# The opening expert tile by halves, and wider idle matmuls through the routing

### Which function is being tuned?

```python
def attn(x, ...):                       # x here is layernorm(x)
    u = x @ W_in + b_in
    gate = sigmoid(x @ W_gate + b_gate)
    h_t = h_{t-1} @ A + u_t @ Bm        # scan over 2048 positions
    return ((hs @ C.T + u @ D.T) * gate) @ W_out + b_out

def ffn(x, router_w, expert_fc, expert_proj):     # x here is layernorm(x)
    probs = softmax(x @ router_w.T)               # 8 experts
    mask = one_hot(argmax(probs), 8)              # one expert per token
    h = square(relu(x @ expert_fc[e]))            # 256 -> 1024
    return sum_e mask[e] * (h @ expert_proj[e].T) # 1024 -> 256

x = x + attn(layernorm(x))    # x: 2 x 2048 x 256
x = x + ffn(layernorm(x))
```

### What does the change do?

The two fetches of the first tile count on semaphores of their own. Normalising, turning, the copy of the high part and the subtraction for the low part are done for rows 0 to 127 behind the first fetch and for rows 128 to 255 behind the second. The two halves are turned into two banks (`bank[4]` and `bank[3]`). Idle matmuls are now 512 columns wide, `ones_r` against the first expert's weights in the rounded type; there are more of them, at other places, and the last 18 are issued ahead of the wait for `ids` and not behind it.

```diff
+        def half_x(h):
+            return bank[4 - h][:, :].rearrange("p (k h c) -> p k h c", h=2, c=P)[:, :, h, :]
...
-            for h in range(2):
+            for h, done in ((0, s_in0), (1, s_in)):
                 pool.indirect_dma_start(fetched[:, h, :], None, scratch[:, :],
-                                        bass.IndirectOffsetOnAxis(ap=ids[:, h:h + 1], axis=0)).then_inc(s_in, 16)
+                                        bass.IndirectOffsetOnAxis(ap=ids[:, h:h + 1], axis=0)).then_inc(done, 16)
...
             act.wait_ge(s_ids, 1)
+            def high_half(h, turned, done):
+                act.wait_ge(turned, 1)
+                act.copy(xe_h[:, :, h * P:(h + 1) * P], half_x(h)).then_inc(done, 1)
+
+            high_half(0, s_xet0, s_xeh0)
+            act.wait_ge(s_in0, 16)
             keep(0)
-            high_x(0)
+            high_half(1, s_xet, s_xeh)
...
+            pe.wait_ge(s_const, 13)
+            pe.wait_ge(s_wsh, PIECES)
             def idle(count):
                 for _ in range(count):
-                    one(bank[5][:, 0:P], ones[:], ones[:])
-
-            idle(8)
-            for n in range(2, R_COUNT - 1, 2):
+                    one(bank[5][:, :], ones_r[:], wh[0][:, 0:512])
+
+            idle(10)
+            for n in range(1, R_COUNT):
                 pe.wait_ge(s_rt, n)
-                idle(3)
-            pe.wait_ge(s_const, 13)
+                idle(2 if n < R_COUNT - 1 else 1)
             pe.wait_ge(s_rt, R_COUNT)
...
             last.then_inc(s_cnt, 1)
-
-
+            idle(2)
             pe.wait_ge(s_tot, 1)
...
-            for n in range(2, 10, 2):
+            for n, count in ((1, 3), (6, 2), (7, 2), (8, 2), (9, 2)):
                 pe.wait_ge(s_rt, R_COUNT + n)
-                idle(3)
+                idle(count)
+            pe.wait_ge(s_pos, 1)
+            idle(4)
             for r in range(NR):
                 for n, step in enumerate(HOT):
                     if r == step.start:
+                        idle((0, 2, 6, 0, 0)[n])
                         pe.wait_ge(s_hot, n + 1)
...
+            idle(18)
             pe.wait_ge(s_ids, 1)
-
-
-            idle(16)
             pe.sem_inc(s_pj, 1)
-            turn_x(0)
+            for h, ready, done in ((0, s_xe0, s_xet0), (1, s_xe, s_xet)):
+                pe.wait_ge(ready, 1)
+                for k in range(KC):
+                    last = pe.transpose(half_x(h)[:, k, :], xe[:, h, k * P:(k + 1) * P], ident[:])
+                last.then_inc(done, 1)
+                idle(3)
...
-            prepare(0)
-            low_x(0)
+            for h, landed, done in ((0, s_in0, s_xe0), (1, s_in, s_xe)):
+                dve.wait_ge(landed, 16)
+                dve.tensor_scalar(xe[:, h, :], fetched[:, h, 0:D], fetched[:, h, CM:CM + 1],
+                                  fetched[:, h, CS:CS + 1], ALU.add, ALU.mult).then_inc(done, 1)
+            for h, ready, done in ((0, s_xeh0, s_xel0), (1, s_xeh, s_xel)):
+                dve.wait_ge(ready, 1)
+                dve.tensor_tensor(xe_l[:, :, h * P:(h + 1) * P], half_x(h),
+                                  xe_h[:, :, h * P:(h + 1) * P].bitcast(F32), ALU.subtract).then_inc(done, 1)
```

More of the change, by code:

```diff
@@ L245, in ssm_moe_kernel @@
         s_in = sem("s_in")
+        s_in0 = sem("s_in0")
+        s_xe0 = sem("s_xe0")
+        s_xet0 = sem("s_xet0")
+        s_xeh0 = sem("s_xeh0")
+        s_xel0 = sem("s_xel0")
         s_xe = sem("s_xe")
@@ L497, in _ @@
             run_tiles(first, end)
-            pool.wait_ge(s_in, end * 32 + 64)
+            pool.wait_ge(s_in, end * 32 + 48)
             pool.wait_ge(s_out, end * 32 + 32)
@@ L670, in keep @@
             def keep(t):
-                act.wait_ge(s_in, t * 32 + 32)
+                act.wait_ge(s_in, t * 32 + 16)
                 act.copy(kept[:, bass.ds(t % 2, 1), :, :].rearrange("p o h d -> p (o h) d"),
@@ L1252, in prepare @@
             def prepare(t):
-                dve.wait_ge(s_in, t * 32 + 32)
+                dve.wait_ge(s_in, t * 32 + 16)
                 for h in range(2):
```

### What does the profiler show before the change?

One profiled execution on the slowest core, in us unless ns is written; L12 is line 12 of the kernel. 1 busy time (PEld: TensorE's weight loads), 2 busy tenths in 40 slices (PEclk: granted clock), 3 DMA queues, 4 the chain that ended last, 5 costly groups with the idle time before them and its releaser, 6 DMA issues.

```text
span 417.7 us, 8947 instructions
## 1 busy us (share of the span) xinstructions
PE 389.8 (93%) x2939; PEld 360.4 (86%) x2939; DVE 263.7 (63%) x552; ACT 219.8 (53%) x429; POOL 231.0 (55%) x241
## 2 busy tenths in 40 slices
PE   3979999999999668899999999999999999999994
PEld 2748788867777667899999999999999999999994
DVE  4869665336777874366676565666766566667662
ACT  2465754524343322565755756645854764585442
POOL 6093486514334224457684686774585576468444
PEclk9999999989999986899999999999999999999998
DMA  7930000000112550116162135161154116100221
GB/s 235 362 157 2 2 2 1 2 0 0 53 55 104 192 220 15 39 32 234 47 200 92 32 119 169 30 230 49 47 136 167 30 39 232 50 26 28 59 53 39
DMA packets 13766, 37.39 MB, mean 90 GB/s; under 512 B 2604, under 2 KB 8111, under 8 KB 11696
## 3 DMA queue, kind: packets, MB, share of 16 engines
q1 hardware_dynamic: 9312, 26.81, 18.0%
q0 software_dynamic: 4064, 10.20, 9.0%
q10 hardware_dynamic: 368, 0.08, 0.1%
HBM read 28.53 MB, written 9.60 MB: 91 GB/s over the span
## 4 chain that ended last, share of the span: by engine, by line
PE 86%; DVE 6%; ACT 3%; issue 2%; POOL 1%; DMA 1%; ACTq 0%; DVEq 0%; POOLq 0%
PE bank L744 24%; PE bank L745 22%; PE bank L746 22%; PE bank L749 9%; PE bank L968 2%; PE bank L826 2%; DVE xn L1046 1%; PE bank L791 1%; PE bank L959 1%; PE bank L883 1%; DMA ab_t_s<-ab_t_dram 1%; PE bank L824 1%; POOL xt_l L413 1%; DVE wh L1243 1%; ACT L520 1%
## 5 line engine op out<-in xcount | busy, mean ns | idle before, releaser
L744 PE MATMUL bank<-xe_h,wl 128*128 128x256 f32 x320 | 90.8, 284 | 1.5 <-DVE xe_l L1262 1.4
L744 PE MATMUL bank<-wh,hid_l 128*128 128x256 f32 x320 | 92.1, 288 | 0.0
L746 PE MATMUL bank<-xe_h,wh 128*128 128x256 f32 x320 | 90.6, 283 | 0.0
L745 PE MATMUL bank<-xe_l,wh 128*128 128x256 f32 x320 | 90.6, 283 | 0.0
L746 PE MATMUL bank<-wh,hid_h 128*128 128x256 f32 x320 | 90.5, 283 | 0.0
L745 PE MATMUL bank<-wl,hid_h 128*128 128x256 f32 x320 | 90.5, 283 | 0.0
L691 ACT ACTIVATE gate<-bank 128x512 f32<-128x512 f32 x80 | 47.6, 596 | 70.1 <-PE bank L746 70.1
L1269 DVE SCALAR_TENSOR_TENSOR bank<-bank,gate 128x512 f32<-128x512 f32 x80 | 55.9, 699 | 35.7 <-ACT gate L691 35.3
L379 POOL TENSOR_TENSOR wl<-wraw,wh 128x1024 fp32r<-128x1024 f32 x28 | 67.0, 2418 | 1.3 <-ACT wh L683 1.1
L744 PEld LDWEIGHTS bank<-xe_h,wl 128*128 128x128 f32 x320 | 61.4, 192 | 1.9 <-DVE xe_l L1262 1.6
L746 PEld LDWEIGHTS bank<-xe_h,wh 128*128 128x128 f32 x320 | 61.4, 192 | 0.0
(11 more groups left out here) (182 smaller groups left out, 728.8 us busy)
## 6 DMA issues: line engine op xcount, KB each, us to landing
wraw<-fc_dram SPq DMA_DIRECT2D x8, 1024.0 KB, 4.9
wraw<-proj_dram SPq DMA_DIRECT2D x8, 1024.0 KB, 5.0
x_rows<-rows SPq DMA_DIRECT2D x4, 1064.0 KB, 4.3
rows<-x_in_dram SPq DMA_DIRECT2D x6, 512.0 KB, 8.6
rows<-x_in_dram SPq DMA_DIRECT2D x4, 256.0 KB, 4.1
fetched<-x_rows,id_in POOLq DMA_INDIRECT x42, 2.9
out_dram<-gate,id_out POOLq DMA_INDIRECT x40
place_s<-place_dram SPq DMA_DIRECT2D x1, 264.0 KB, 6.6
```

Of the source, the lines that this page charges most:

```text
L744: pe.matmul(dst, lhs[1], rhs[0], start=start, stop=False)
L745: pe.matmul(dst, lhs[0], rhs[1], start=False, stop=False)
L746: return pe.matmul(dst, lhs[0], rhs[0], start=False, stop=stop)
```

### How long did it take before?

| | |
|---|---|
| time, median of 3 runs (lowest to highest) | 418.24 us (415.94 to 420.71) |
| profiled execution, its own time / span | 419.4 us / 417.7 us |
| TensorE busy, mean granted clock | 389.8 us (93%), 0.976 |
| chain that ended last, shares | TensorE 86%, VectorE 6%, ScalarE 3% |
| last mixer matmul to first expert matmul | 140 to 172.3 us |
| steps of the choice on VectorE, one after the other | 0.45 us apart |
| last step of the choice (`onehot`) ends / first matmul of the count, behind idle matmuls, starts | 148.24 / 148.82 us |
| matmuls of 256 columns in the expert stage, one after the other at full clock | 0.12 us apart |
| the two fetches of the first tile are issued | 164.41 and 165.81 us |

### What was expected?

The prediction took one chain from the routing on (VectorE's routing steps, slot matmuls, ids, first tile's gather and split, then TensorE) to set the end; 1.9 + 0.5 + 0.9 + 1.0 = 4.3 us gained gave 413.9 us, range 411.8 to 417.3.

### Faster or slower?

Run time stayed within half a per cent, down by 0.44%.

The changed kernel takes 416.45 us (median of 19 runs, 413.45 to 419.14), the kernel before 417.96 us in the same comparison (19 runs, 415.88 to 420.73). The ratio is 0.9956, interval 0.9935 to 0.9977: about 1.8 us faster, where 4.3 were forecast. The traced execution took 413.45 us, the fastest of the 19, with a span of 411.4 us and a mean granted clock of 0.994 (before: 417.7 us and 0.976). So it has to be read with care: it shows what the change can give, not what it gives in a typical execution.

The account below looks back on a forecast made before the run.

Parts of the forecast that it names:

- the path and the way of the gain: From the routing on, one chain to TensorE sets the end; starting the experts earlier ends the kernel earlier by as much.
- at full clock about 0.1 us each is left for the last eight: Last slot matmuls of the routing: denser TensorE keeps its clock, so the ids come near 162, 1.9 us gained.
- the 18 idle matmuls behind them: Ahead of the ids: some 0.23 us each at full clock, about 4 us, ending before the second half lands; 0.8 to 1.1 us.
- a clock that falls only at the sparse slot matmuls: Rival in the routing's slot matmuls: some 3 us of the gain would be left; no chance of its own given.
- 1.9 us in the slots: Slot matmuls of the routing: at full clock they end sooner behind VectorE's last operand, ids 1.9 us earlier.
- 0.5 us in the count of tokens: Stage before the slot matmuls: idle matmuls no longer hold the counting back by 0.5 us, if the clock holds there.
- 0.9 for the idle matmuls out of the way: Behind the ids: idle matmuls no longer hold TensorE after normalising; 0.8 to 1.1 us, entered as 0.9 in the sum.
- 1.0 for the halves: First tile: only half of normalising, turning, copying and subtracting stays behind the second fetch; some 1.2 us less, ScalarE's copy may take 0.2.

### Why was the prediction wrong?

The prediction had the path and the way of the gain right and the size of the gain wrong: 4.3 us were forecast (413.9 us, range 411.8 to 417.3), and 1.8 us measured (416.45 us, ratio 0.9956; in a second comparison 2.6 us, ratio 0.9939). In what follows, the stage is the way from the first routing step to the first expert matmul.

- **The main cause: the clock that the forecast counted on does not hold in most executions.** The step that failed is that the wider idle matmuls would keep TensorE at full clock up to the slot matmuls ("at full clock about 0.1 us each is left for the last eight"), with the 18 idle matmuls behind them also costed at full clock. In the two traces of the changed kernel the granted clock is 1.00 through that stretch, and the stage takes 25.9 us against 29.5 and 29.7 us before: 3.7 us, near the forecast. But both traces are of the fastest execution of their series. With the same idle matmuls in front, a kernel that turns and splits the first tile whole was traced with the clock down to 0.50 (1.2 GHz) in the last slot matmuls; the 18 idle matmuls then took 6.86 us in place of 4.43 and stood in front of the turn. Of 29 executions of the changed kernel 21 had a mean clock of 0.992 or less. When only the slot matmuls were widened, from 50 to 300 columns, all six executions stood at 0.993 or more, the time was 415.30 us, and the ratio was 0.9904 (0.9868 to 0.994), that is 4.0 of 419.5 us (2.5 to 5.5): about the gain that the forecast had. So the runs show that the low clocks go with the slot matmuls; that just the low executions of the changed kernel fell there is inferred from it, as none of them was traced.
- **How much of the missing gain that explains.** The 21 executions take 1.4 us more in the mean than the other 8 (416.9 against 415.5 us). That makes 1.0 us over all 29, of the 1.1 to 1.9 us between the traced 3.7 and the measured 2.6 and 1.8. The grouping is rough, since a mean clock doesn't say where the clock fell. Widening the slot matmuls took 1.2 to 1.5 us off the median of the changed kernel in the two other comparisons, though it makes the stage 0.4 us longer. What then remains stays open: the intervals of the measured gains are wide (1.0 to 2.7 us in the first comparison, 1.3 to 3.8 us in the second), and the stage begins at 140.46 to 142.79 us in eight traces, for reasons that were not looked into.
- **The rival was named but priced too low.** The prediction allowed for "a clock that falls only at the sparse slot matmuls" and left 3 us of the gain, though its own sum had 1.9 us of the 4.3 in those matmuls. With the idle matmuls between the slot matmuls taken out, so that the clock fell there, the stage took 28.59 us and the kernel 418.77 us (ratio 0.9982): 1.0 us of the stage's gain left. A fall costs twice. Most of it, 2.0 us, lies ahead of the ids, the list of row numbers that the slot matmuls make; 0.7 us lie behind them, as the 18 wide idle matmuls, longer at the lower clock (5.93 us in that trace, 4.43 at full clock), stand ahead of the turn of the first tile's rows: TensorE came to it 1.64 us after the first half was normalised, and 0.25 us after in the changed kernel's trace. The measured 1.8 and 2.6 us lie between 1.0 and 3.7 us, as a mixture of both kinds of executions would.
- **The ids: right where the clock holds.** Forecast were 1.9 us in the slots and 0.5 us in the count of tokens. First routing step to ids: 21.11 and 20.85 us before, 18.76 us in both traces of the change, so 2.1 to 2.35 us. In the first pair of traces the slot matmuls end 1.13 us behind VectorE's last operand in place of 2.98, and the count starts 0.06 us behind the choice in place of 0.58.
- **Behind the ids: the halves gave less than forecast.** Forecast were 1.9 us, 0.9 for the idle matmuls out of the way and 1.0 for the halves; measured 8.36 and 8.84 us before, 7.09 and 7.16 us after, so 1.2 to 1.75 us. Before, TensorE came to the turn 0.93 us after the tile was normalised, after the change 0.06 us after the second half was: 0.87 us, as forecast. The halves make the rest, 0.4 us in this pair of traces: the last normalising takes 0.41 us and not 0.73, and from the last turn to the first expert matmul it is 1.88 us and not 2.01. In that trace TensorE starts 0.57 us after its operand is ready, which the chain gives to no engine; three idle matmuls and the reading of the tile bounds stand there in its program. In the second trace of the changed kernel, with the same program, that gap is 0.20 us, and the same sums with the second trace of the kernel before leave 0.87 and 0.8 us for the two terms. What the gap is was not tried.
- **What the halves are worth in time is not shown.** With the halves alone, and the old idle matmuls behind the ids, the kernel took as long as before (ratio 1.0003): TensorE came to the turn only 0.63 us after the second half was normalised, so the halves were turned together. The idle matmuls alone gave 0.9953, both together 0.9939 in the same comparison, with intervals that overlap.

The Trainium skill, page "TensorE: Matmul & The Clock Gate", section "The HAM clock gate", says that the activity window of the clock is free-running and not reset when a kernel starts, so that the point of a transition varies from run to run. The traces are in keeping with it: the same TensorE program up to the ids kept 1.00 in two traces and fell to 0.50 in a third. That the window is the reason no run here shows. The Trainium skill, same page, section "HAM oscillation", traces the repeated fall of a kernel's clock to waits of TensorE for transfers between its matmuls. The measurement goes further here: TensorE was recorded busy for 1.90 of 2 us ahead of the fall and 1.96 of the 2 us in which it came, and the clock fell all the same. In the same windows of the changed kernel's trace it was busy for 1.92 and 1.96 us, and the clock held.

### What carries over to other kernels?

A trace of one execution can't show whether a clock holds: look at the mean clocks of all executions beside their times, and take the traced one as typical only if its time is near the median. Idle matmuls put ahead of work to hold the clock are a bet with two sides: when the clock falls anyway they stand in front of that work for longer (18 of them for 5.93 and 6.86 us, 4.43 at full clock). And a busy TensorE in the profile is not yet one that keeps its clock; here six copies of the same columns in the slot matmuls, for 0.45 us, took the ratio from 0.9939 and 0.9956 to 0.9904 on top of the idle matmuls, with intervals that still overlap.

### What had not been expected of the hardware

- The granted clock fell during back-to-back slot matmuls of 50 columns with TensorE 1.96 of 2 us busy; with the same columns and the same 1.96 of 2 us it stayed at 1.00 in another trace, and with 300 columns it stayed there too.
- Six times the columns cost little: the last 24 slot matmuls took 3.71 us with 300 columns and 3.26 us with 50, waits between them included. Behind VectorE's last operand 1.58 and 1.13 us were left.
- Filling one place in the program went with a narrower spread of the whole kernel: the times range over 4.1 to 5.7 us with 50 columns (414.91 to 419.00 in 10 runs, 413.45 to 419.14 in 19) and over 1.1 us with 300 (414.89 to 416.00, 6 runs). Six runs are few for a range, and this place doesn't decide alone: with the idle matmuls between the slot matmuls taken out the range is 1.7 us (12 runs), in the kernel before 4.85 us (19) and 5.7 us (31), and the clock falls in the slot matmuls in every trace of these two.
